# D*x written into the y bank by VectorE from the turned x, in place of GpSimd's dx and TensorE's turns of it

### What does this kernel compute?

```python
D_res = D[None, None, :, None] * padl(x)          # x: the convolved, silu'd input
xs = x * dt[..., None]
...
Y_diag = jnp.einsum('bhcij,bcjhd->bcihd', Gm * L, xs)
...
Y_off = jnp.einsum('bckhn,bchdn,bhck->bckhd', C, states, state_decay)
y = (Y_diag + Y_off).reshape(b, l + pad, NH, HD) + D_res
y = y[:, :l].reshape(b, l, DIN)
y = y * jax.nn.silu(gate)
...                                                # group norm, output projection
```

### What was edited?

GpSimd's 64 products dx = D * x per sequence, the buffer dx, and TensorE's four turns of dx per step (128 steps) are removed. Instead, after xs, VectorE multiplies the turned x in ps_x by D, one value per head, and writes the product straight into ps_y (seed_y); TensorE's mask products wait for it and add onto it. D is brought as one row of 128 values, copied to all partitions: two small strided loads within device memory gather it at the start, a third spreads it. The turns of y wait for the seed of the next step where they waited for its xs, and the seed waits until y_sum of the step before has been read out of ps_y. One early use of ps_y marks its four products as one accumulation group.

```diff
--- before.py
+++ after.py
@@ -91,6 +91,7 @@
 def layer_kernel(nc, x_in, w_xbc, w_dt, w_gate, w_out, w_base, w_routed, w_lora_b, params,
                  dt_bias, a_log, ident_in, tri_in, rows_rhs_in, rows_lhs_in, expert_ids, out):
     cum_dram = nc.dram_tensor("cum_rows", [HEADS, CUM_ROWS, SEQ], BF16, kind="Internal").ap()
+    d_dram = nc.dram_tensor("d_heads", [GROUPS, 2 * HT, P // HEAD_DIM], F32, kind="Internal").ap()
     with ExitStack() as ctx:
         def sb(name, shape, dt=F32):
             return ctx.enter_context(nc.sbuf_tensor(name, shape, dt))
@@ -136,7 +137,6 @@
         xs = sb("xs", [P, HALF_CH])
         xs_hi = sb("xs_hi", [P, HALF_CH], BF16)
         xs_lo = sb("xs_lo", [P, HALF_CH], BF16)
-        dx = sb("dx", [P, 2, HT, SEQ])
         xd = sb("xd", [P, HALF_CH])
         state = sb("state", [P, HALF_CH])
         state_dec = sb("state_dec", [P, HALF_CH])
@@ -156,6 +156,7 @@
         bias = sb("bias", [HEADS, 1])
         alog_b = sb("alog_b", [P, HEADS])
         a_b = sb("a_b", [P, HEADS])
+        d_b = sb("d_b", [P, HEADS])
         ssq = sb("ssq", [P, STEPS])
         var = sb("var", [P, CHUNKS])
         rstd = sb("rstd", [P, CHUNKS])
@@ -208,7 +209,7 @@
         diff_done, decay_done = sem("diff_done"), sem("decay_done")
         mix_done, mix_hi_done, mix_lo_done = sem("mix_done"), sem("mix_hi_done"), sem("mix_lo_done")
         x_turned, xs_done, xs_hi_done, xs_lo_done = sem("x_turned"), sem("xs_done"), sem("xs_hi_done"), sem("xs_lo_done")
-        dx_done = sem("dx_done")
+        d_stored, d_in, seed_done = sem("d_stored"), sem("d_in"), sem("seed_done")
         xd_done = sem("xd_done")
         yoff_ready, yoff_done = sem("yoff_ready"), sem("yoff_done")
         ds_ready, state_done = sem("ds_ready"), sem("state_done")
@@ -308,13 +309,13 @@
 
             return g + (b * (GROUPS + 1) + 2)
 
-        def dx_no(b, g, k):
-
-            return g * (2 * HT) + (b * 2 * HT * GROUPS + HT + k)
-
         def bg_no(b, g, c):
 
             return g * CHUNKS + (b * GROUPS * CHUNKS + c + 1)
+
+        def seed_no(b, g, s):
+
+            return g * STEPS + (b * GROUPS * STEPS + s + 1)
 
         def gate_step(b, g, s):
 
@@ -360,6 +361,10 @@
         @block.sync
         def _(sp):
             sp.dma_start(part[:, :, :], x_in[0].rearrange("(c p) n -> p c n", p=P)).then_inc(x_loaded, 16)
+            with nc.allow_non_contiguous_dma("one D of each head"):
+                for q in range(P // HEAD_DIM):
+                    sp.dma_start(d_dram[:, :, q], params[1:GROUPS + 1, q * HEAD_DIM, PAR_D:PAR_D + 2 * HT]
+                                 ).then_inc(d_stored, 16)
             for dst, src in ((ident[:, :], ident_in), (tri[:, :], tri_in), (ids[:, :], expert_ids),
                              (lora_b[:, :, :], w_lora_b), (bias[:, :], dt_bias),
                              (alog_b[:, :], a_log.to_broadcast([P, HEADS])),
@@ -429,6 +434,9 @@
                     sp.dma_start(rows_lhs[rows, slot, :], mix_lo[0:P:2, 0, :]).then_inc(masks_in, 16)
 
             load_first(0)
+            sp.wait_ge(d_stored, 16 * 2)
+            sp.dma_start(d_b[:, :], d_dram.rearrange("g k q -> (g k q)").unsqueeze(0).to_broadcast([P, HEADS])
+                         ).then_inc(d_in, 16)
             for b in range(BATCH):
                 for i in range(2, len(FIRST_TILES)):
                     n = first_no(b, i)
@@ -608,7 +616,8 @@
                 pe.wait_ge(dt_a, b + 1)
                 a_all = y_off[:, :]
                 for c in range(CHUNKS):
-                    last = nc.tensor.matmul(ps_y[:, chunk(c)], a_all[:, chunk(c)], tri[:, :], start=True, stop=True)
+                    last = nc.tensor.matmul(ps_y[:, chunk(c)], a_all[:, chunk(c)], tri[:, :], start=(c == 0),
+                                            stop=(c == CHUNKS - 1), skip_group_check=True)
                 last.then_inc(cum_turned, 1)
                 nc.tensor.matmul(ps_x[:, :], tri[:, :], a_all, start=True, stop=True)
                 nc.tensor.matmul(ps_s[:, :], ones[:, :], a_all, start=True, stop=True).then_inc(cum_ready, 1)
@@ -648,20 +657,6 @@
                         nc.tensor.matmul(ps_s[:, :], c_keep[:, s % CHUNKS, :], state[:, :],
                                          start=True, stop=True).then_inc(yoff_ready, 1)
 
-                def open_sum(g, s):
-
-                    h, c = (s // CHUNKS) % 2, s % CHUNKS
-                    if s == CHUNKS:
-                        pe.wait_ge(dx_done, dx_no(b, g, HT))
-                    if s in (0, STEPS):
-                        pe.wait_ge(dx_done, dx_no(b, g, 2 * HT if s else 0))
-                    if not (isinstance(g, int) and g == 0 and s == 0):
-                        pe.wait_ge(ysum_done, gate_step(b, g, s - 1))
-                    for t in range(HT):
-                        nc.tensor.matmul(ps_y[:, chunk(t)], dx[:, h, t, chunk(c)], ident[:, :], is_transpose=True,
-                                         start=(t == 0), stop=False, skip_group_check=True)
-
-
                 pe.wait_ge(conv_done, first_no(b, HALF_0_TILES - 1) - b)
                 pe.wait_ge(cum_split, b + 1)
                 pe.wait_ge(cum_exps, 2 * b + 2)
@@ -670,7 +665,6 @@
                 open_step(0, 0)
                 for i in range(HALF_0_TILES, len(FIRST_TILES)):
                     first_tile(i)
-                open_sum(0, 0)
 
                 def body(g, last_group):
                     steps = LAST_TILE_STEPS if last_group else TILE_STEPS
@@ -689,6 +683,7 @@
 
                         pe.wait_ge(mix_lo_done, done(b, g, s))
                         pe.wait_ge(xs_lo_done, done(b, g, s))
+                        pe.wait_ge(seed_done, seed_no(b, g, s))
                         for j in range(HALF_HEADS):
                             cols = slice(j * HEAD_DIM, (j + 1) * HEAD_DIM)
                             for m, xx in ((mix_hi, xs_hi), (mix_hi, xs_lo), (mix_lo, xs_hi)):
@@ -721,14 +716,13 @@
 
                         pe.wait_ge(y_done, done(b, g, s))
                         if not is_last(last_group, s):
-                            pe.wait_ge(xs_done, done(b, g, s + 1))
+                            pe.wait_ge(seed_done, seed_no(b, g, s + 1))
                         for t in range(HT):
                             last = nc.tensor.transpose(ps_x[:, chunk(t)], y[:, chunk(t)], ident[:, :])
                         last.then_inc(y_turned, 1)
 
                         if not is_last(last_group, s):
                             carry(g, s + 1)
-                            open_sum(g, s + 1)
 
                         for i, tile in enumerate(steps[s]):
                             key = ("tile", s, i)
@@ -1052,13 +1046,6 @@
             pool.sem_inc(xs_lo_done, CREDIT)
             pool.sem_inc(y_done, CREDIT)
 
-            def make_dx(h, t, made, which):
-
-                pool.wait_ge(conv_done, made)
-                o = PAR_D + which * HT + t
-                nc.gpsimd.tensor_tensor(dx[:, h, t, :], x_cm[:, h, t, :], par[:, o:o + 1].to_broadcast([P, SEQ]),
-                                        ALU.mult).then_inc(dx_done, 1)
-
             nc.gpsimd.memset(minus_half[:, :], -0.5)
             nc.gpsimd.memset(ones[:, :], 1.0).then_inc(consts_done, 1)
             pool.wait_ge(consts_done, 1)
@@ -1089,26 +1076,6 @@
                 def lo_xs(g, s):
                     pool.wait_ge(xs_hi_done, done(b, g, s))
                     nc.gpsimd.tensor_tensor(xs_lo[:, :], xs[:, :], xs_hi[:, :], ALU.subtract).then_inc(xs_lo_done, 1)
-
-                pool.wait_ge(par_done, par_no(b, -1))
-                for t in range(HT):
-                    make_dx(0, t, first_no(b, FIRST_TILES.index(("x0", t))) - b, 2)
-
-                def ready_dx(g, s, last):
-
-                    if s == 0:
-                        return [(1, 0, first_no(b, HALF_0_TILES) - b if isinstance(g, int) and g == 0 else
-                                 tile_no(b, g - 1, 6, 0, False) - b, 1)]
-                    if s == 1:
-                        return [(1, 1, tile_no(b, g - 1, 7, 0, False) - b, 1),
-                                (1, 2, tile_no(b, g, 0, 0, last) - b, 1)]
-                    if s == 2:
-                        return [(1, 3, tile_no(b, g, 1, 0, last) - b, 1)]
-                    if last or s < CHUNKS:
-                        return []
-                    return {4: [(0, 0, tile_no(b, g, 3, 1, last) - b, 2)], 5: [(0, 1, tile_no(b, g, 4, 0, last) - b, 2)],
-                            6: [(0, 2, tile_no(b, g, 5, 0, last) - b, 2), (0, 3, tile_no(b, g, 5, 1, last) - b, 2)],
-                            7: []}[s]
 
                 pool.wait_ge(cum_exps, 2 * b + 2)
                 make_xd(0, 0)
@@ -1150,10 +1117,6 @@
                             nc.gpsimd.tensor_tensor(rstd[:, c:c + 1], var[:, c:c + 1], minus_half[:, :],
                                                     ALU.pow).then_inc(rstd_done, 1)
 
-                        if s == 0:
-                            pool.wait_ge(par_done, par_no(b, g))
```

(14 more changed lines are left out.)

### What did one profiled run look like?

One profiled execution on the slowest core, in us unless ns is written; L12 is line 12 of the kernel. 1 busy time (PEld: TensorE's weight loads), 2 busy tenths in 40 slices (PEclk: granted clock), 3 DMA queues, 4 the chain that ended last, 5 costly groups with the idle time before them and its releaser, 6 DMA issues.

```text
span 1867.1 us, 33017 instructions
## 1 busy us (share of the span) xinstructions
PE 1754.8 (94%) x10664; PEld 1364.6 (73%) x10792; DVE 1338.5 (72%) x1945; ACT 1429.0 (77%) x2146; POOL 1108.0 (59%) x968
## 2 busy tenths in 40 slices
PE   5799999999999999998778999999999999999976
PEld 4577777777777777776556777777777777777754
DVE  6667677777777777776676776777777777777665
ACT  4788888888888888887147888888888888888851
POOL 3456666566666666664335666666656676666541
PEclk9999999999999999999789999999999999999987
DMA  4112221222212122111321221212122221212110
GB/s 141 62 53 75 69 68 46 80 66 77 69 46 82 67 68 74 48 51 47 96 89 47 69 76 51 74 69 74 43 78 69 74 69 46 95 54 68 47 57 23
DMA packets 48827, 124.15 MB, mean 66 GB/s; under 512 B 15136, under 2 KB 15648, under 8 KB 40336
## 3 DMA queue, kind: packets, MB, share of 16 engines
q1 hardware_dynamic: 48784, 123.60, 20.1%
HBM read 120.39 MB, written 2.88 MB: 66 GB/s over the span
## 4 chain that ended last, share of the span: by engine, by line
PE 44%; issue 15%; POOL 15%; DVE 11%; ACT 10%; DMA 3%; SPq 1%; POOLq 0%; ACTq 0%; DVEq 0%
PE ring L504 11%; PE ring L506 10%; PE ring L505 10%; POOL wg_lo L1049 4%; POOL tile_lo L1041 4%; DVE conv L1228 4%; DMA load_raw<-w_out 3%; PE ps_s L687 3%; PE ps_y L695 2%; PE ps_s L648 2%; POOL xs_lo L1091 2%; POOL dx L1059 2%; ACT L830 1%; ACT wo_hi L813 1%; PE ps_x L641 1%
## 5 line engine op out<-in xcount | busy, mean ns | idle before, releaser
L1228 DVE SCALAR_TENSOR_TENSOR conv<-ring,par,conv 128x511 f32<-128x511 f32 (+2 forms) x480 | 358.0, 747 | 49.5 <-ACT conv L820 37.3
L1041 POOL TENSOR_TENSOR tile_lo<-tile_raw,tile_hi 128x512 fp32r<-128x512 f32 x162 | 207.2, 1287 | 197.1 <-ACT tile_hi L793 197.1
L1129 POOL TENSOR_TENSOR y<-y_sum,gate 128x512 f32<-128x512 f32 x128 | 165.4, 1292 | 245.8 <-DVE y_sum L1383 219.1
L504 PE MATMUL ring<-xn_hi,tile_hi 128*128 128x512 f32 x648 | 269.5, 416 | 10.7 <-DVE conv L1228 5.0
L1410 DVE TENSOR_TENSOR yt_lo<-ps_x,yt_hi 128x512 fp32r<-128x512 f32 x128 | 88.5, 691 | 239.8 <-ACT yt_hi L976 239.8
L506 PE MATMUL ring<-xn_hi,tile_lo 128*128 128x512 f32 x648 | 256.9, 396 | 0.0
L505 PE MATMUL ring<-xn_lo,tile_hi 128*128 128x512 f32 x648 | 256.1, 395 | 0.0
L504 PE MATMUL ring<-wg_hi,xn_hi 128*128 128x512 f32 x536 | 220.4, 411 | 2.7 <-POOL wg_lo L1049 2.0
L504 PE MATMUL ring<-wo_hi,yt_hi 128*128 128x512 f32 x512 | 207.2, 405 | 13.3 <-DVE yt_lo L1410 13.3
L1359 DVE TENSOR_TENSOR mix_lo<-ps_diff,mix_hi 128x1024 bf16<-128x1024 f32 x128 | 156.5, 1223 | 84.5 <-ACT mix_hi L937 84.4
L1049 POOL TENSOR_TENSOR wg_lo<-load_raw,wg_hi 128x512 fp32r<-128x512 f32 x136 | 175.6, 1315 | 64.8 <-ACT wg_hi L801 62.6
(11 more groups left out here) (179 smaller groups left out, 4485.4 us busy)
## 6 DMA issues: line engine op xcount, KB each, us to landing
tile_raw<-w_xbc SPq DMA_DIRECT2D x160, 256.0 KB, 2.7
load_raw<-w_gate SPq DMA_DIRECT2D x32, 1024.0 KB, 4.9
load_raw<-w_out SPq DMA_DIRECT2D x32, 1024.0 KB, 4.9
part<-x_in SPq DMA_DIRECT2D x2, 1024.0 KB, 6.0
rows_rhs<-cum_rows SPq DMA_DIRECT2D x128, 6.0 KB
rows_lhs<-cum_rows SPq DMA_DIRECT2D x128, 6.0 KB
load_raw<-w_base SPq DMA_DIRECT2D x2, 1024.0 KB, 4.9
x_cm<-x_in SPq DMA_DIRECT2D x2, 1024.0 KB, 5.3
```

Of the source, the lines that this page charges most:

```text
L504: nc.tensor.matmul(dst, lh, rh, start=(k == 0), stop=False)
L1041: nc.gpsimd.tensor_tensor(tile_lo[:, slot, :], tile_raw[:, slot, :], f(tile_hi[:, slot, :]), ALU.subtract).then_inc(tile_lo_done, 1)
L1129: nc.gpsimd.tensor_tensor(y[:, :], y_sum[:, :], gate[:, s % 2, :], ALU.mult).then_inc(y_done, 1)
L1228: ins = nc.vector.scalar_tensor_tensor(out=total[:, d:SEQ], in0=ring[:, bank, 0:SEQ - d], scalar=par[:, o + 3 - d:o + 4 - d], in1=total[:, ...
```

### How long did it take before?

| | before |
|---|---|
| median of 3 runs | 1867.54 us (1867.49 to 1871.93) |
| profiled execution: time, span | 1869.35 us, 1867.1 us |
| TensorE matmul busy | 1754.8 us (94%) |
| VectorE busy | 1338.5 us (72%), 1945 instructions |
| ScalarE busy | 1429.0 us (77%) |
| GpSimd busy | 1108.0 us (59%), 968 instructions |
| mean granted TensorE clock | 0.978 |

### What was expected?

The prediction took TensorE to bound the kernel: 1867.5 us less 45 for the removed turns of dx, plus 5 for the last groups, gave about 1827 us, range 1816 to 1845.

### What happened to the run time?

About level: a run takes 0.23% less time than it did.

| | before | after |
|---|---|---|
| median of 17 runs each, same sessions | 1869.44 us | 1865.68 us |
| lowest to highest | 1867.49 to 1875.63 | 1862.14 to 1869.37 |
| profiled execution's span | 1867.1 us | 1861.3 us |
| start of the first y_sum | 75.53 us | 81.16 us |
| median length of a full group (start of its first y_sum to the next group's) | 103.70 us | 102.84 us |

The ratio of after to before is 0.9977, with a 95% interval of 0.9968 to 0.9987: 0.23% faster, about 4 us, where 40 us had been forecast. The two profiled spans differ by 5.8 us. They add up so: the start lost 5.6 us, the 14 full groups gained 13.5, the last groups and what lies behind them lost 2.0 (0.9 and 1.1).

What follows compares the result with a forecast made beforehand.

Steps and rivals of the forecast that it cites:

- TensorE bounds the kernel here, so what leaves its queue leaves the time: Between 400 and 450 us TensorE's matmuls are busy 49.79 of 50 us, so time removed from its queue shortens the kernel.
- The size of what left the queue: TensorE's four turns of dx per step: 0.35 us lost in each of 128 steps, 45 us in all.
- The new product hides on VectorE: One added VectorE product per step, 0.68 us, ends before the mix begins; most of 87 us hides.
- The rival by which it would push mix, yt_lo and taps out by its full length: VectorE's product delays each step 0.68 us, TensorE waits 87 us for 45 saved: about 1909 us; slower given 0.04.
- What GpSimd's products of dx were worth: GpSimd's removed products of dx: counted as nothing, since GpSimd is idle 19 of the 50 us.
- The start gains about as much as the small loads of D cost: At the kernel's start, gain and cost of the small loads of D about cancel.
- The last groups of a sequence give little: TensorE is busy 21.64 of 25 us there, so 16 steps of both sequences give little, some 5 us off the sum.

### Why was the prediction wrong: TensorE's queue became shorter as meant, but a loop of two other engines stood 0.9 us a group behind it?

The forecast was 1827 us, 40 us faster. The kernel became 0.23% faster (0.13 to 0.32%), 1869.44 to 1865.68 us.

**The main cause.** A second limit was nearly as long as TensorE's queue. A sequence is walked in 8 groups of 8 steps; the last group of each sequence apart, 14 groups are full. In the step from 403.35 us on, ScalarE works 7.4 us without a break (silu of the conv, table load, exp, rounding of xs, table load, silu of the gate, rounding of y, squares, rounding of the mix), VectorE then 4.1 us (mix_lo, y_off, three taps), and its taps release ScalarE's next silu. This step is 11.52 us long in the trace of before and in that of after. (In a later step of the group the chain that ended last runs over GpSimd and a load of weights of 5.1 us instead, before as after.) Over a full group TensorE's queue took 103.70 us before, and after the change the group took 102.84: of the 3.9 us a group that left TensorE's queue, as the pair of runs below shows, 0.9 came through. About 2 us a group TensorE now spends in waits for yt_lo, the low part of y, from VectorE (three waits, of 1.1, 0.5 to 0.7 and 0.2 us), where it had none from the second group on; the rest is spread over starts a little later than before. Two measurements show it. With VectorE's new product (the seed: D * x, written into the bank of y) left out of the changed kernel, so that VectorE loses 88 us of work, a group still takes 102.79 us and the time is 1862.55 us: what holds the group is not what was added. With most of ScalarE's table loads taken out of both kernels (both silus replaced by a copy, except around step 0 of a group), the changed kernel takes 1850.56 us and the kernel before 1882.10: 31.5 us for the same change, and 3.46 us a group where TensorE's clock stayed up. In that changed kernel 76% of the chain that ended last is TensorE's, where it was 5% with the silus. So it is shown that ScalarE's path held the gain back and the new product did not; that VectorE's taps close the loop is read from the timeline, and no run shortened them.

**"TensorE bounds the kernel here, so what leaves its queue leaves the time": the step that failed.** Its first half held. With ScalarE relieved by 2.56 us a step the kernel before did not shorten its groups (103.9 us), and in the kernel before itself TensorE had no wait from the second group of a sequence on. The second half does not follow from the first. A TensorE busy 49.79 of 50 us says nothing of how long the next limit is. The busy times of the others, which the forecast took for their distance, were no guide: ScalarE was busy 41.78 of 50 us and VectorE 34.96, and yet the two together had no room, because in this loop each works while the other waits. It could be read before: ScalarE's waits in these steps were for VectorE's taps (2.92 and 2.12 us), VectorE's for ScalarE's roundings (1.70 us ahead of yt_lo, 0.83 ahead of mix_lo). The forecast read VectorE's waits as room for the new product, which they were, and did not follow them round. The Trainium skill ("Perfetto Trace Analysis", Identifying the Most-Contended Engine) says that a tensor engine's matmul busy share is no good measure of how near it is to its roofline. No run here measures the distance to the roofline; what the trace after adds is that TensorE is busy 49.02 of 50 us in the same window even with 5% of the chain.

**The size of what left the queue** was given as 0.35 us a step, from the start of the turns of dx to the start of the next matmul. In that step it is 0.44: the matmul behind the turns had itself taken longer, and from the turns of y to the second product of the tile the step went from 1.97 to 1.53 us. With ScalarE relieved in both kernels, a group without TensorE's own waits fell from 103.75 to 99.83 us, 3.9 us or 0.49 a step. That term was too small, and the loss of the gain has nothing to do with it.

**The new product hides on VectorE**: right. It was forecast at 0.68 us and takes 0.69, ends at 406.3 us just as the mix may begin, and leaving it out shortens no group. The rival by which it would push mix, yt_lo and taps out by its full length, for 1909 us, found nothing of the kind. What GpSimd's products of dx were worth, counted as nothing, no run separates; its share of the chain fell from 15 to 2%.

**"The start gains about as much as the small loads of D cost": wrong by 6 us.** x, whose load is issued first, landed at 12.77 us instead of 6.22, with the two strided loads of D (64 values of 4 bytes each, written apart from one another) issued right behind it. With these loads put behind the first loads of x and weights, x landed at 6.39 us, and the time fell to 1856.37 us: ratio to before 0.9937 (0.9918 to 0.9955) instead of 0.9977. So the change is worth about 0.6%, and more than half of that was given away in the first 13 us.

**The last groups of a sequence give little**: right. TensorE is busy there 21.64 of 25 us before and 21.29 after, and from the start of the last group of the first sequence to the first group of the second it took 195.15 us before and 196.09 after (194.42 with the loads of D put behind the first loads).

### What carries over to other kernels?

When one engine is busy all the time, ask how long the next limit is before its work is made less: follow the waits of the other engines round until they meet themselves, and add up that loop. Here 7.4 us of one engine and 4.1 of another made a loop of 11.52 us that neither's busy share (84 and 70% of the window) betrays, and only 0.9 us of the 3.9 saved in a group got through. Put small scattered loads behind the load that the kernel starts with, even when they are issued after it.

### What did the runs show of the hardware that was not expected?

- Two loads of 64 scattered 4-byte values each delayed a load of 1 MB that had been issued before them, from landing at 6.22 us to 12.77. All went out by the same queue. In the first 6 us as much was moved as before (206 and 202 GB/s); from 6 to 12 us it was 50 GB/s instead of 337, with the DMA engines as busy (a share of 1.02 and 0.99). Where on their way the loads met, no run here shows.
- A scaled copy of 50 values per partition on VectorE took 2.37 us instead of 0.18 when GpSimd's 128 x 1024 subtraction ran, and both ended together. The Trainium skill ("SBUF — State Buffer", SBUF: two separate sides) calls the port pair that the two engines share an exclusive lock, held for a whole instruction; the trace agrees.
- After a wait of 1.84 us TensorE's clock fell to 1.2 GHz for about 3.5 us in six groups and stayed at 2.4 GHz in six others, with the same instructions and the same wait (changed kernel, both silus copied but around step 0); each fall cost about 1.55 us. Waits of 1.1 us in each group of the changed kernel cost no clock. So taking work from a busy engine can cost clock as well, and why only some groups had it stays open.
- Replacing both silus by a copy saved the kernel before 6 us in all, though it took 254 table loads of 1.28 us from ScalarE. The Trainium skill ("ScalarE: Activation LUTs", What ACT_TABLE_LOAD costs) gives about 1283 ns for one, and the trace has 1283 ns. The page adds a drain of about 1380 ns to every switch; in the step shown the next activation starts 0.01 to 0.02 us behind the table load and the load 0.02 us behind the activation before it, so these traces show no such drain.
